# Loading and normalising the first two token tiles ahead of the lookup table and bit 0, in a gated attention and look-up-table layer

### Which function is being tuned?

```python
def fake_quant(x, scale, zp):
    q = jnp.clip(jnp.round(x / scale + zp), 0, 255)
    return (q - zp) * scale

# x (2,1024,2048), ctx (2,2048,2048), qweight: bit planes, lut4 (2048,16)
x = x + tanh(g_xattn) * (fake_quant(layernorm(x), s1, z1) @ fake_quant(ctx, s2, z2))
w = take_along_axis(lut4, idx, axis=1)      # idx: 4 bits of each weight, out of the planes
x = x + tanh(g_ffn) * (einsum('bsi,oi->bso', layernorm(x), w) + bias)
```

### Which lines change?

The table's and the planes' loads are issued behind x tiles 0 and 1. VectorE takes the statistics and the scale of tiles 0 and 1 first, with the steps on the table put between the dependent steps of tile 1's scale, then bit 0, then tiles 2 and 3, and only then `tanh_used` and the first mask (`some(13)` in place of `some(1)` and `some(12)`). GpSimd scales tile 3 behind all of unit 0's leaves, where it was behind the first leaf of unit 1. ScalarE makes its leaf of unit 0 behind `q1_copy(3)`, and takes the second piece of ctx ahead of tile 2 and the fourth ahead of `r_high`. TensorE takes the second piece of ctx for tiles 0 and 1 ahead of `q1_fill(4)` to `(6)`. All the rest is as it was.

```diff
         @block.sync
             sp.dma_start(par[:, :], par6.partition_broadcast(P)).then_inc(par_in, 16)
-            sp.dma_start(lut[:, :, :], lut4.rearrange("(t p) v -> p t v", p=P)).then_inc(lut_in, 16)
...
-            load_planes(0)
             for t in range(NT):
                 sp.dma_start(xs[:, t], x_v[t]).then_inc(x_in[t], 16)
                 if t == 1:
+                    sp.dma_start(lut[:, :, :], lut4.rearrange("(t p) v -> p t v", p=P)).then_inc(lut_in, 16)
+                    load_planes(0)
                     load_ctx(0, 0)
...
         @block.gpsimd
                     leaf_made(n, i)
-                    if (n, a) == (1, 0):
-                        scale(NT - 1)
...
             leaves(0)
+            scale(NT - 1)
             zero_points()
...
         @block.scalar
             top_slot(1)
-            act.wait_ge(lut_ready, 1)
-            leaves(0)
             root(1, slice(0, 1))
             scale(0)
             root(2, slice(1, 2))
...
             q1_copy(2)
+            q1_copy(3)
+            act.wait_ge(lut_ready, 1)
+            leaves(0)
             root(3, slice(2, 4))
-            q1_copy(3)
+            ctx_scale(0, 1)
             scale(2)
-            ctx_scale(0, 1)
...
             ctx_scale(0, 2)
+            ctx_scale(0, 3)
             r_high()
-            ctx_scale(0, 3)
             r_low()
...
         @block.vector
+            def lut_steps():       # the same seven operations on the table, a yield behind each dependent one
...
-            def root_of(n, t, between=lambda: None):
+            def root_of(n, t, between=lambda: None, aside=lambda: None):
+                def chain(inst):
+                    a = step(inst)
+                    aside()
+                    after(a)
...
-            bit0(0)
-            tanh_used()
             x_stats(0)
             normal_q1(1, slice(0, 1))
             x_stats(1)
-            normal_q1(2, slice(1, 2))
-            some(1)
+            steps = lut_steps()
+            normal_q1(2, slice(1, 2), lambda: next(steps, None))
+            for _ in steps:
+                pass
+            bit0(0)
             x_stats(2)
             x_stats(3)
             normal_q1(3, slice(2, 4))
-            some(12)
+            tanh_used()
+            some(13)
             x1_chunk(0)
...
         @block.tensor
             x1_piece(0, 0, p0)
             row_sums(p0)
+            x1_piece(0, 1, p0)
             q1_fill(4)
             q1_fill(5)
             q1_fill(6)
-            x1_piece(0, 1, p0)
             q1_fill(7)
```

More of the change, by code:

```diff
@@ L634, in _ @@
                     step(V.tensor_scalar(der[rows, CZP:CZP + 1], czh[rows, :], 1.0, None, ALU.mult))
[L637 to L651, removed]
@@ L652, in _ @@
-            V.tensor_tensor(lutd[:, :, :], pairs[:, :, :, 1], pairs[:, :, :, 0], ALU.subtract).then_inc(lut_ready, 1)
+            def lut_steps():
+                dve.wait_ge(lut_in, 16)
+                a = step(V.tensor_reduce(rmax[:, 0], lut[:, :, :], AX.X, ALU.max, apply_absolute_value=True))
+                yield
+                after(a)
+                ri = rmax[:, :, :].rearrange("p a b -> p (a b)").bitcast(I32).rearrange("p (a b) -> p a b", a=4)
+                a = step(V.tensor_scalar(ri[:, 1], ri[:, 0], 0x7F800000, None, ALU.bitwise_and))
+                yield
+                after(a)
+                a = step(V.tensor_scalar(ri[:, 1], ri[:, 1], float(16 << 23), None, ALU.max))
+                yield
+                after(a)
+                step(V.tensor_scalar(ri[:, 2], ri[:, 1], -1.0, float(268 << 23), ALU.mult, ALU.add))
+                a = step(V.tensor_scalar(ri[:, 3], ri[:, 1], float(14 << 23), None, ALU.subtract))
+                yield
+                after(a)
+                power = rmax[:, 2].rearrange("p (t v) -> p t v", v=1).broadcast_to([P, OT, LEVELS])
+                a = step(V.tensor_tensor(lut[:, :, :], lut[:, :, :], power, ALU.mult))
+                yield
+                after(a)
+                pairs = lut[:, :, :].rearrange("p t (l e) -> p t l e", e=2)
+                V.tensor_tensor(lutd[:, :, :], pairs[:, :, :, 1], pairs[:, :, :, 0], ALU.subtract).then_inc(lut_ready, 1)
@@ L737, in x_stats, with normal_q1 @@
                 step(V.bn_aggr(mv1[:, t], st1[:, t].rearrange("p a n -> p (a n)")))
-            def root_of(n, t, between=lambda: None):
+            def root_of(n, t, between=lambda: None, aside=lambda: None):
+                def chain(inst):
+                    a = step(inst)
+                    aside()
+                    after(a)
                 between()
                 dve.wait_ge(root_ready, n)
[L743 to L749, removed]
+                chain(V.reciprocal(lnp[:, INV, t], ln[:, ROOT, t]))
+                chain(V.tensor_tensor(ln[:, HALF, t], ln[:, NEG_VAR, t], lnp[:, INV, t], ALU.mult))
+                chain(V.tensor_tensor(lnp[:, ERR, t], ln[:, HALF, t], lnp[:, INV, t], ALU.mult))
+                chain(V.tensor_scalar(ln[:, GAIN, t], lnp[:, ERR, t], 0.5, 1.5, ALU.mult, ALU.add))
+                chain(V.tensor_tensor(lnp[:, RSTD, t], ln[:, GAIN, t], lnp[:, INV, t], ALU.mult))
+            def normal_q1(n, t, aside=lambda: None):
                 after(own.n)
@@ L752, in normal_q1 @@
                 V.tensor_scalar(shift[:, t], mv1[:, t, 0], -1.0, None, ALU.mult).then_inc(shift_ready, 1)
+                aside()
                 dve.wait_ge(shift_ready, n)
-                root_of(n, t, between)
+                root_of(n, t, aside=aside)
                 step(V.tensor_scalar(lq[:, 0, t], lnp[:, RSTD, t], col(RS1), None, ALU.mult))
```

### What did one profiled run look like?

One profiled execution on the slowest core, in us unless ns is written; L12 is line 12 of the kernel. 1 busy time (PEld: TensorE's weight loads), 2 busy tenths in 40 slices (PEclk: granted clock), 3 DMA queues, 4 the chain that ended last, 5 costly groups with the idle time before them and its releaser, 6 DMA issues.

```text
span 232.7 us, 3167 instructions; the slowest of 8 cores (230.9 to 232.7 us)
## 1 busy us (share of the span) xinstructions
PE 193.1 (83%) x1121; PEld 111.1 (48%) x1121; DVE 202.0 (87%) x313; ACT 137.2 (59%) x134; POOL 162.4 (70%) x149
## 2 busy tenths in 40 slices
PE   0003979999999999976985799999999968997984
PEld 0003546455444545645873589545544524453441
DVE  3898899689998999994999965989999999999941
ACT  8438696997878935856336345575638155254230
POOL 8593099946765975698599278999397975979000
PEclk9999999999999999999999799999999999999999
DMA  4999989899999200000000100110001000010111
GB/s 81 282 332 327 340 232 326 232 259 308 335 341 288 88 4 0 3 0 3 0 0 4 44 0 3 45 45 0 4 0 45 8 37 4 0 45 0 48 45 45
DMA packets 13507, 24.45 MB, mean 105 GB/s; under 512 B 2736, under 2 KB 3760, under 8 KB 12976
## 3 DMA queue, kind: packets, MB, share of 16 engines
q1 hardware_dynamic: 13488, 24.19, 33.5%
HBM read 22.09 MB, written 2.10 MB: 104 GB/s over the span
## 4 chain that ended last, share of the span: by engine, by line
PE 52%; DVE 26%; issue 9%; ACT 7%; DMA 4%; SPq 1%; POOL 1%; DVEq 0%; ACTq 0%; POOLq 0%
PE acc L954 23%; DVE leaf L705 16%; DVE st L735 4%; PE tp L878 4%; DMA xs<-x 4%; PE acc L966 3%; PE acc L967 3%; PE acc L968 3%; ACT area L509 3%; DVE mk L684 2%; PE acc L984 2%; PE acc L986 2%; PE acc L985 2%; PE tp L903 2%; PE tp L885 2%
## 5 line engine op out<-in xcount | busy, mean ns | idle before, releaser
L337 POOL TENSOR_SCALAR leaf<-b,lutd,lut 128x1024 f32<-128x1024 uint8 x113 | 134.1, 1194 | 34.1 <-DVE leaf L705 24.8
L705 DVE COPY_PREDICATED leaf<-mk,leaf 128x1024 f32<-128x1024 uint8 (+1 forms) x119 | 143.3, 1245 | 7.5 <-POOL leaf L337 4.2
L954 PE MATMUL acc<-area,q_area 128*128 128x512 f16 x256 | 61.6, 386 | 0.6 <-ACT area L459 0.5
L954 PEld LDWEIGHTS acc<-area,q_area 128*128 128x128 f16 x256 | 25.2, 99 | 30.0 <-issue 1.7
L459 ACT ACTIVATE area<-area,par,der 128x2048 uint8<-128x2048 f32 x16 | 33.3, 2093 | 3.8 <-DMA area<-ctx 3.8
L475 ACT ACTIVATE area<-tp 128x1024 f16<-128x1024 f32 (+1 forms) x9 | 8.4, 930 | 30.4 <-PE tp L878 30.4
L984 PE MATMUL acc<-area 128*128 128x512 f16 x64 | 24.3, 379 | 0.7 <-ACT area L479 0.7
L985 PE MATMUL acc<-area 128*128 128x512 f16 x64 | 24.3, 379 | 0.0
L986 PE MATMUL acc<-area 128*128 128x512 f16 x64 | 24.3, 379 | 0.0
L878 PE MATMUL tp<-ident,leaf 128*128 128x128 f32 x128 | 16.9, 274 | 5.0 <-DVE leaf L705 4.0
L966 PE MATMUL acc<-area,wT_lower 128*128 128x256 f16 x64 | 18.3, 285 | 2.5 <-ACT area L509 2.5
(11 more groups left out here) (119 smaller groups left out, 258.9 us busy)
## 6 DMA issues: line engine op xcount, KB each, us to landing
area<-ctx SPq DMA_DIRECT2D x16, 1024.0 KB, 10.9
xs<-x SPq DMA_DIRECT2D x4, 1024.0 KB, 13.9
out<-q_area SPq DMA_DIRECT2D x8, 256.0 KB, 2.0
qw<-planes SPq DMA_DIRECT2D x4, 256.0 KB, 6.7
lut<-lut SPq DMA_DIRECT2D x1, 64.0 KB, 3.7
par<-par SPq DMA_DIRECT2D x1, 3.0 KB, 3.0
bia<-bias SPq DMA_DIRECT2D x1, 4.0 KB, 15.1
```

The source lines that it names most:

```text
L337: G.tensor_scalar(leaf[:, i] if i else first_leaf(n), b0_bytes(n), lutd[:, n // 2, i:i + 1], lut[:, n // 2, 2 * i:2 * i + 1], ALU.mult, AL ...
L705: V.copy_predicated(L[dst][:, part], mk_bytes[:, bit - 1, part], L[src][:, part]).then_inc(selected, 1)
L954: last = T.matmul(bank(c, t), q1T[:, t, k], q2[:, c % 2, k], start=k == 0, stop=k == KT - 1)
```

### What were the times without the change?

| what | value |
|---|---|
| median of three runs | 235.92 us |
| profiled execution, its own time | 234.72 us |
| its span (slowest core; all cores 230.9 to 232.7) | 232.7 us |
| TensorE matmul busy | 193.1 us (83%) |
| VectorE busy | 202.0 us (87%) |
| ScalarE busy | 137.2 us (59%) |
| GpSimd busy | 162.4 us (70%) |
| chain that ended last, by engine | PE 52%, DVE 26%, issue 9%, ACT 7%, DMA 4% |

### Did it help?

Slower: a run takes 1.8% more time than it did.

The kernel after takes 240.4 us (median of 10 runs, 238.1 to 241.36) where the kernel before takes 236.21 us (median of 10 runs beside them). The ratio is 1.018, with a 95% interval of 1.0143 to 1.0218: slower by 1.8%, where 233.8 us was forecast. In some executions of each kernel some cores show a lower granted clock and take longer; every ratio here compares executions without that, which is why it can differ from the ratio of two plain medians.

A forecast was written before the change was run, and what follows sets the result against it. TensorE, then VectorE, was taken to set the pace; both leaving chunk 0 some 2 us earlier, with most reaching the end, gave 235.9 - 2.1 = 233.8 us, range 230.8 to 236.4. The 2.1 us was not summed term by term.

The forecast's parts named there:

- What bounds the kernel: TensorE sets the pace from about 31 to 148 us, then VectorE to 212 us; both leave chunk 0 some 2 us earlier.
- Tile 0: At the head, the load of x tile 0 lands 2 to 3 us earlier than 10.6 us.
- The step that failed: In the head, tile 2's scale, which started at 28.85 us, starts about 1.3 us earlier; no term for late loads.
- The gain expected from the engines' order: In the head, GpSimd finishes tile 3 about 1.4 us earlier than 33.66 us; TensorE gains 1.4 to 2.4 us.
- The way named for slower: GpSimd, some 2.7 us of leaves behind at 34 us, keeps VectorE waiting in every later unit: about 238 us.

### Why was the prediction wrong?

The kernel was slower by 1.8% (240.4 us against 236.21 us) mainly because the loads of the third and fourth token tiles (tiles 2 and 3) were issued late, and they were issued late because the 64 KB table now stood behind tiles 0 and 1 in the one queue. The steps of the prediction one by one follow; the milestone used is VectorE's mask of unit 6, a fixed point of its program near the middle of the kernel, at 115.45 us before (mean of the eight cores).

*What bounds the kernel.* I said that TensorE sets the pace to about 148 us and VectorE behind it, so that what counts is when both leave the first column chunk of ctx (chunk 0). That fits, with the opposite sign: VectorE's first addition of chunk 0 came 4.1 us later on the mean of the cores, its mask of unit 6 3.46 us later, and the cores' spans were 3.86 us longer.

*Tile 0.* I expected it 2 to 3 us earlier than 10.6 us. It was there at 7.5 to 8.8 us (mean 8.2 us), so this was right.

*The step that failed.* I took it that tiles 2 and 3 would be there when VectorE came to them, since the bytes ahead of them are the same in both orders; the prediction has tile 2's scale about 1.3 us earlier, without a term for the loads of tiles 2 and 3. It started 4.3 us later (33.14 against 28.85 us on the profiled cores). The main cause is the place of the 64 KB table in the queue. With the table issued behind x tiles 0 and 1, the next issue takes 2.65 to 4.67 us in place of 0.57 us, tile 2 is issued at 7.2 to 8.5 us in place of 3.7 to 3.8 us, and it is there some 3 us later. With the table's load alone put back ahead of tile 0, and all else as changed, the kernel took 234.82 us, at a ratio of 0.9965 (0.9925 to 1.0005) to the kernel before, where the full change has 1.018 (1.0143 to 1.0218). With the planes' load alone put back it had 1.0147 (1.0081 to 1.0213), so it is not the planes. Why the queue holds the issue behind the table stays open.

*The table's own arrival.* The prediction had no term for it either. It landed 13.7 to 16.3 us after its issue (3.3 to 4.1 us when it stood first), and VectorE waited up to 1.87 us for it. This was not what cost the time: with the planes' load alone put back six of the eight cores had no such wait and the kernel was slow all the same.

*The gain expected from the engines' order.* I put some 2 us on the whole, a sum that the prediction does not work out term by term. With both loads put back and only the engines' order changed, the ratio was 1.0049 (0.9973 to 1.0126) and the mask of unit 6 came 0.2 us earlier; with the table's load alone put back, the mask came 0.66 us earlier. So at most a small gain was there. GpSimd was to begin its leaves near 19 us and to finish tile 3 at about 32.3 us, 1.4 us earlier than before. With the table alone put back it began at 21.1 us and finished tile 3 at 34.1 us (means of the cores; 33.45 us before), and tile 2's scale began at 28.8 us (28.6 us before). A part of this is that tile 0 was only 0.9 us earlier there. TensorE did one piece of ctx 3.4 us earlier when both loads were put back, and then waited 1.80 us for tile 3. VectorE's first addition of chunk 0 came later in that run (47.2 us in place of 45.65 us, means), as its selecting steps began later; what it no longer waited in stage A made this up.

*The way named for slower.* It was GpSimd falling behind by 2.7 us of leaves and keeping VectorE waiting, for about 238 us. VectorE's waits for GpSimd's leaves rose from 4.2 to 5.8 us on the profiled cores, but on two other cores after the change they were 2.4 us, and these had the mask of unit 6 at 118.9 and 119.2 us all the same. So this is not what made the kernel slower.

*The clock.* I had no term for it. TensorE's granted clock was half for some 3.4 us at about 33 us on six of eight cores, behind idle time that the late tiles had made. On the profiled core eight matmuls took 3.53 us in place of 1.90 us there. The six cores had the mask of unit 6 at 119.2 us on the mean, the two without the stretch at 117.9 and 118.0 us, so it may account for about 1.3 us of the loss on those six. It is not needed for the loss: the two cores without it are still 2.5 us late at the mask, and had spans of 235.0 and 234.9 us, 2.2 us and more over the slowest core before. Two later stretches of half clock add some 1.6 us each to the second half, and where both fall on one core that core ends last; this was read in one execution, and how often they fall together was not tested.

### What carries over to other kernels?

A load's place in the queue can cost in two ways: by the bytes ahead of it, and by how long the issues ahead of it are held up (here 2.65 to 4.67 us behind one load of 64 KB). When a load in many small rows is moved behind large ones, look at how long the issue behind it takes, and check the arrival of the loads behind as well as of the one that was brought forward. Here tile 0 came 2.2 us earlier and nothing was gained by it: moving a tile forward helps only if the last tile of the same stage, and the engine that treats it, come forward as well.

### What did the runs show of the hardware?

The table (64 KB, 1,024 rows of 64 bytes) issued in 0.42 to 0.43 us wherever it stood in the queue, but the planes' issue behind it took 0.57 us when nothing but the parameters was ahead of the table, 2.65 to 4.67 us when 2 MB of x was. A piece of ctx in the planes' place behind the table took 3.75 to 4.52 us. The planes (256 KB in rows of 1 KB) behind the same 2 MB took 0.43 us and left the next issue at 0.74 to 1.59 us. A long issue does not need small rows just ahead of it: before, the three pieces of ctx behind tile 3 took 13.3 to 14.9 us to issue. What limits the queue (outstanding rows, or something else) was not measured.

The DMA engines were not short of work meanwhile: on core 0 after the change, 6.43 MB had moved by 24 us, on core 0 before 6.07 MB. Tile 2 came later all the same, by as much as it was issued later: on that core it was there 16.8 us after its issue at 7.48 us, and before 17.5 us after its issue at 3.73 us.

With the two small loads issued by ScalarE, at nearly the same moment as the first tile, tile 0 took from 7.8 to 15.0 us from its issue at 1.18 us, by core of one execution.
